# Down products of the last two planes by token halves, and a new order of the jobs

## The edit

In the last piece the down products of planes 6 and 7 are no longer the jobs `fa6` and `fa7`, each over all four tiles, but `fb0` (both planes, tiles 0 and 1, bank `f0`) and `fb1` (both planes, tiles 2 and 3, bank `f1`). VectorE's addition of each half waits for its own job. The first half of the last piece is normalised by ScalarE (`nd0`, `fin0`) and the second by VectorE (`fl1`). VectorE's last jobs stand as `ef0 ef1 bs1 bs0 fl1 nd0`, where they stood as `ef0 bs0 ef1 fl0 bs1 fl1`. The whole lists `ORDER` and `BANKS` are replaced: all pieces keep their jobs, in another sequence and with other banks.

```diff
 ORDER = """
-za1.0 za0.0 z1.0 idb.0 z0.0 ez1.0 ez0.0 za1.1 h0.0 h1.0 eh0.0 d0.0 x0.0 za0.1 eh1.0 d1.0 x1.0 xa.0 cen.0 xb.0 exa.0 mwk0.0 exb.0 mwk1.0 emk0.0 z1.1
...
-c5.3 conv4.3 c6.3 silu1.3 conv5.3 ab0.3 ab1.3 conv6.3 c7.3 big1.3 silu2.3 conv7.3 ab2.3 sj6.3 big2.3 sj7.3 tq6.3 fin0.2 tq7.3 bf.3 rm6.3 mx.3 rm7.3
-emx.3 amx.3 sc2.3 sl.3 fs.3 ys0.3 ys1.3 yr0.3 ys2.3 yr1.3 fa0.3 fa1.3 yx6.3 yr2.3 fa2.3 nd1.2 yx7.3 fa3.3 yz6.3 fa4.3 yz7.3 fa5.3 fin1.2 fa6.3 fa7.3
-ef0.3 bs0.3 ef1.3 rr0.3 fl0.3 bs1.3 rr1.3 fl1.3
+za0.0 za1.0 z1.0 z0.0 ez1.0 ez0.0 za0.1 h0.0 h1.0 eh0.0 d0.0 x0.0 za1.1 eh1.0 d1.0 x1.0 xa.0 cen.0 xb.0 exa.0 mwk1.0 exb.0 mwk0.0 emw1.0 emk1.0 z1.1
...
+conv5.3 ab1.3 c6.3 big1.3 silu2.3 conv6.3 c7.3 ab2.3 conv7.3 big2.3 sj7.3 sj6.3 tq7.3 bf.3 fin1.2 tq6.3 rm7.3 mx.3 rm6.3 emx.3 amx.3 sc2.3 nd0.2
+fin0.2 sl.3 fs.3 ys0.3 ys1.3 yr0.3 ys2.3 yr1.3 fa0.3 fa1.3 yx6.3 yr2.3 fa2.3 yx7.3 fa3.3 yz6.3 fa4.3 yz7.3 fa5.3 fb0.3 fb1.3 ef0.3 ef1.3 bs1.3 bs0.3
+rr1.3 fl1.3 rr0.3 nd0.3 fin0.3
 """.split()
...
             def store(half, it):
-                sp.wait_ge(*made(f"fl{half}" if it == LAST else f"fin{half}", it))
+                sp.wait_ge(*made("fl1" if (half, it) == (1, LAST) else f"fin{half}", it))
...
             def down(m, it):
-                pe.wait_ge(*made(f"yz{m}" if it == LAST and m >= 6 else f"yr{m // 2}", it))
+                pe.wait_ge(*made(f"yr{m // 2}", it))
                 for n in range(TILES[it]):
                     last = nc.tensor.matmul(ps(f"f{n // 2}", it)[:, (n % 2) * D:(n % 2 + 1) * D], yq[:, m, n * P:(n + 1) * P],
                                             w2q[:, m, :], start=False, stop=(m == NM - 1 and n % 2 == 1))
                 over(last, f"fa{m}", it)
+
+            def down_half(half, it):
+
+                for m in (6, 7):
+                    pe.wait_ge(*made(f"yz{m}", it))
+                    for n in (2 * half, 2 * half + 1):
+                        last = nc.tensor.matmul(ps(f"f{half}", it)[:, (n % 2) * D:(n % 2 + 1) * D], yq[:, m, n * P:(n + 1) * P],
+                                                w2q[:, m, :], start=False, stop=(m == NM - 1 and n % 2 == 1))
+                over(last, f"fb{half}", it)
...
             def ef(half, it):
                 job, h1 = f"f{half}", h1s[it % 2]
-                dve.wait_ge(*made("fa7", it))
+                dve.wait_ge(*made(f"fb{half}" if it == LAST else "fa7", it))
                 dve.wait_ge(inv2_made, it + 1)
```

More of the change, by code:

```diff
@@ L51 @@
 ORDER = """
-za1.0 za0.0 z1.0 idb.0 z0.0 ez1.0 ez0.0 za1.1 h0.0 h1.0 eh0.0 d0.0 x0.0 za0.1 eh1.0 d1.0 x1.0 xa.0 cen.0 xb.0 exa.0 mwk0.0 exb.0 mwk1.0 emk0.0 z1.1
-emw1.0 emk1.0 emw0.0 pmw0.0 mrv1.0 ez1.1 pmw1.0 mrv0.0 emr1.0 emv1.0 pmk0.0 mgg.0 emv0.0 emr0.0 z0.1 pmk1.0 ws.0 pmr0.0 w1.0 pmv0.0 ez0.1 k.0 ew1.0
-pmr1.0 pmv1.0 emg1.0 w2.0 emg0.0 r.0 ew2.0 pmg1.0 pmg0.0 h1.1 ek.0 er.0 ed.0 wp.0 sp.0 v1.0 eh1.1 kda.0 h0.1 kdb.0 a0.0 v0.0 kdc.0 a1.0 ev0.0 g1.0
-eh0.1 kdd.0 a2.0 wq.0 za1.2 a3.0 za0.2 ea.0 eg1.0 ev1.0 at.0 g0.0 eat.0 sb.0 sa.0 cp.0 d1.1 eg0.0 d0.1 o1.0 cs.0 x1.1 x0.1 o0.0 eo1.0 ov1.0 pw1.0 xa.1
@@ L56 @@
[L56 to L79, removed]
@@ L80 @@
-c0.3 rr1.2 tu1.3 eu5.3 tu2.3 conv0.3 rr0.2 c1.3 tu3.3 eu6.3 nd0.2 c2.3 u7.3 conv1.3 eu7.3 c3.3 conv2.3 tu7.3 silu0.3 tu4.3 tu5.3 conv3.3 c4.3 tu6.3
-c5.3 conv4.3 c6.3 silu1.3 conv5.3 ab0.3 ab1.3 conv6.3 c7.3 big1.3 silu2.3 conv7.3 ab2.3 sj6.3 big2.3 sj7.3 tq6.3 fin0.2 tq7.3 bf.3 rm6.3 mx.3 rm7.3
-emx.3 amx.3 sc2.3 sl.3 fs.3 ys0.3 ys1.3 yr0.3 ys2.3 yr1.3 fa0.3 fa1.3 yx6.3 yr2.3 fa2.3 nd1.2 yx7.3 fa3.3 yz6.3 fa4.3 yz7.3 fa5.3 fin1.2 fa6.3 fa7.3
-ef0.3 bs0.3 ef1.3 rr0.3 fl0.3 bs1.3 rr1.3 fl1.3
+za0.0 za1.0 z1.0 z0.0 ez1.0 ez0.0 za0.1 h0.0 h1.0 eh0.0 d0.0 x0.0 za1.1 eh1.0 d1.0 x1.0 xa.0 cen.0 xb.0 exa.0 mwk1.0 exb.0 mwk0.0 emw1.0 emk1.0 z1.1
@@ new lines @@
+emw0.0 emk0.0 pmw0.0 pmk1.0 mrv0.0 ws.0 pmk0.0 z0.1 pmw1.0 mrv1.0 ez0.1 k.0 emr0.0 idb.0 pmr0.0 emr1.0 w1.0 emv0.0 pmr1.0 emv1.0 mgg.0 ew1.0 ek.0
+pmv0.0 w2.0 emg1.0 r.0 ew2.0 emg0.0 pmv1.0 pmg1.0 wp.0 v1.0 er.0 pmg0.0 ed.0 ez1.1 v0.0 sp.0 kda.0 ev1.0 g0.0 za0.2 eg0.0 kdb.0 ev0.0 kdc.0 a0.0 a1.0
+g1.0 kdd.0 a2.0 wq.0 h1.1 a3.0 za1.2 ea.0 eg1.0 eh1.1 at.0 h0.1 eat.0 sb.0 sa.0 cp.0 eh0.1 d1.1 o0.0 x1.1 d0.1 o1.0 x0.1 eo0.0 ov0.0 pw0.0 xa.1 eo1.0
+cs.0 ov1.0 pw1.0 n0.0 xb.1 exa.1 mrv0.1 exb.1 n1.0 mwk1.1 emv0.1 emr0.1 t0.0 emw1.1 pmr0.1 t1.0 emk1.1 z1.2 et1.0 pmv0.1 et0.0 yg1.0 yg0.0 mwk0.1
@@ new lines @@
+ez1.2 pmw1.1 yh.0 emw0.1 pmk1.1 emk0.1 mrv1.1 y0.0 pmw0.1 emv1.1 emr1.1 pmk0.1 y1.0 l0.0 pmr1.1 w1.1 l1.0 lr0.0 r.1 ew1.1 nb0.0 lr1.0 ln0.0 pmv1.1 k.1
+er.1 nb1.0 am0.0 ln1.0 mgg.1 am1.0 ek.1 xq0.0 w2.1 emg0.1 xq1.0 z0.2 sp.1 ew2.1 pmg0.1 qt0.0 qt1.0 ed.1 v1.1 eqt0.0 kda.1 ez0.2 u0.0 u1.0 v0.1 eqt1.0
+kdb.1 eu0.0 ev1.1 u2.0 eu1.0 u3.0 ev0.1 kdc.1 u4.0 eu2.0 a0.1 eu3.0 u5.0 a1.1 eu4.0 emg1.1 u6.0 eu5.0 tu0.0 kdd.1 tu1.0 c0.0 a2.1 eu6.0 conv0.0 pmg1.1
+tu2.0 c1.0 tu3.0 c2.0 a3.1 conv1.0 c3.0 u7.0 ea.1 g0.1 conv2.0 silu0.0 eu7.0 conv3.0 at.1 ab0.0 h0.2 eat.1 silu1.0 sa.1 ab1.0 tu5.0 g1.1 sb.1 big1.0
@@ new lines @@
+tu4.0 tu6.0 c4.0 o0.1 eg1.1 conv4.0 c5.0 eg0.1 o1.1 conv5.0 eo0.1 c6.0 ov0.1 silu2.0 h1.2 conv6.0 pw0.1 eo1.1 ov1.1 tu7.0 za0.3 pw1.1 c7.0 ab2.0
+conv7.0 eh1.2 n0.1 silu3.0 z0.3 big2.0 eh0.2 n1.1 ab3.0 d1.2 t1.1 big3.0 t0.1 za1.3 et1.1 d0.2 et0.1 bf.0 yg1.1 yg0.1 mx.0 x1.2 yh.1 emx.0 y0.1 sc2.0
+x0.2 s2.0 l0.1 xa.2 ys0.0 lr0.1 y1.1 nb0.1 exa.2 ys1.0 ln0.1 ys2.0 yr0.0 fs.0 mwk1.2 ys3.0 yr1.0 fa0.0 emk1.2 yr2.0 fa1.0 l1.1 fa2.0 yr3.0 fa3.0 am0.1
+fa4.0 ez0.3 fa5.0 lr1.1 emw1.2 fa6.0 pmk1.2 fa7.0 mwk0.2 ef1.0 pmw1.2 ef0.0 z1.3 emk0.2 bs0.0 pmk0.2 bs1.0 xb.2 ez1.3 rr0.0 mrv1.2 emw0.2 exb.2 rr1.0
@@ new lines @@
+xq0.1 nb1.1 nd1.0 nd0.0 mrv0.2 pmw0.2 emr1.2 ln1.1 k.2 emr0.2 am1.1 qt0.1 ek.2 pmr0.2 emv1.2 w1.2 xq1.1 emv0.2 mgg.2 pmr1.2 ew1.2 fin1.0 w2.2 emg1.2
+pmv1.2 h1.3 ew2.2 emg0.2 pmv0.2 qt1.1 r.2 pmg1.2 eh1.3 fin0.0 pmg0.2 v0.2 er.2 ed.2 sp.2 eqt0.1 v1.2 eqt1.1 d1.3 ev0.2 kda.2 u0.1 u1.1 eu0.1 u2.1
+eu1.1 u3.1 kdb.2 ev1.2 u4.1 eu2.1 h0.3 eu3.1 kdc.2 tu0.1 eh0.3 u5.1 eu4.1 a0.2 c0.1 u6.1 tu1.1 kdd.2 eu5.1 u7.1 c1.1 tu2.1 conv0.1 a1.2 c2.1 a2.2
+eu6.1 d0.3 tu3.1 eu7.1 a3.2 conv1.1 c3.1 tu4.1 ea.2 x0.3 tu5.1 c4.1 tu6.1 conv2.1 silu0.1 at.2 g1.2 x1.3 conv3.1 eat.2 c5.1 tu7.1 g0.2 sb.2 sa.2
@@ new lines @@
+conv4.1 c6.1 o1.2 silu1.1 conv5.1 c7.1 o0.2 eo1.2 conv6.1 eg1.2 ab0.1 ov1.2 xb.3 eo0.2 conv7.1 pw1.2 xa.3 ab1.1 ov0.2 silu2.1 big1.1 eg0.2 exa.3 pw0.2
+n1.2 ab2.1 mwk1.3 silu3.1 big2.1 mwk0.3 exb.3 n0.2 ab3.1 emw0.3 t1.2 big3.1 t0.2 et0.2 pmw0.3 emk0.3 et1.2 mrv1.3 bf.1 yh.2 yg1.2 mx.1 yg0.2 pmk0.3
+emr1.3 y0.2 emx.1 pmr1.3 emw1.3 emk1.3 fs.1 y1.2 pmw1.3 emv1.3 l0.2 pmk1.3 mrv0.3 l1.2 lr0.2 w1.3 sc2.1 emr0.3 s2.1 ew1.3 nb0.2 pmr0.3 k.3 ln0.2 ys0.1
+pmv1.3 ys1.1 yr0.1 r.3 ek.3 emv0.3 lr1.2 yr1.1 ys2.1 pmv0.3 fa0.1 er.3 fa1.1 ys3.1 yr2.1 fa2.1 w2.3 nb1.2 am0.2 yr3.1 fa3.1 fa4.1 ln1.2 sp.3 fa5.1
@@ new lines @@
+xq0.2 fa6.1 am1.2 fa7.1 ew2.3 qt0.2 ef1.1 v1.3 bs1.1 eqt0.2 v0.3 ef0.1 rr1.1 ed.3 xq1.2 kda.3 u0.2 ev0.3 qt1.2 eu0.2 u1.2 mgg.3 eqt1.2 nd1.1 kdb.3
+eu1.2 u2.2 ev1.3 u3.2 eu2.2 a0.3 eu3.2 u4.2 kdc.3 fin1.1 u5.2 tu1.2 eu4.2 a1.3 eu5.2 tu0.2 kdd.3 u6.2 c0.2 a2.3 c1.2 conv0.2 u7.2 eu6.2 a3.3 eu7.2
+bs0.1 tu2.2 ea.3 tu3.2 c2.2 at.3 emg0.3 rr0.1 c3.2 conv1.2 pmg0.3 tu4.2 eat.3 tu5.2 c4.2 sa.3 sb.3 conv2.2 silu0.2 o1.3 emg1.3 conv3.2 pmg1.3 tu6.2
+eo1.3 o0.3 ab0.2 ov1.3 nd0.1 conv4.2 pw1.3 c5.2 g0.3 silu1.2 conv5.2 eo0.3 c6.2 yh.3 ov0.3 fin0.1 tu7.2 n1.3 pw0.3 g1.3 ab1.2 conv6.2 c7.2 n0.3 eg0.3
@@ new lines @@
+conv7.2 silu2.2 t1.3 t0.3 eg1.3 big1.2 et1.3 et0.3 yg1.3 ab2.2 yg0.3 silu3.2 big2.2 y0.3 ab3.2 y1.3 big3.2 l0.3 bf.2 lr0.3 l1.3 mx.2 nb0.3 emx.2 lr1.3
+ln0.3 sc2.2 nb1.3 am0.3 ln1.3 s2.2 fs.2 ys0.2 xq0.3 ys1.2 qt0.3 yr0.2 eqt0.3 ys2.2 fa0.2 yr1.2 fa1.2 ys3.2 u0.3 yr2.2 fa2.2 am1.3 fa3.2 yr3.2 fa4.2
+fa5.2 xq1.3 fa6.2 eu0.3 qt1.3 fa7.2 eqt1.3 u1.3 ef1.2 u2.3 eu1.3 ef0.2 u3.3 eu2.3 u4.3 bs1.2 eu3.3 u5.3 eu4.3 tu0.3 bs0.2 rr1.2 tu1.3 c0.3 tu2.3 eu5.3
+conv0.3 u6.3 rr0.2 c1.3 tu3.3 eu6.3 conv1.3 u7.3 c2.3 eu7.3 conv2.3 c3.3 tu5.3 silu0.3 tu4.3 tu7.3 conv3.3 c4.3 tu6.3 ab0.3 conv4.3 c5.3 silu1.3 nd1.2
@@ L138 @@
 BANKS = """
-01234501340140132403150421530405341324134124312345142345263745610742673463715630421537423160753462352041732051462354126735461754606720316450
-713524056247052642051307246374610327467454230623750142306754635737563475634375637546
+01234510341034102314032410325130513541351341534510343045316704316742367453601472563125052374165752440250324651340275314567304526735463710521
+430520134041367605240210524365017436574656425307214563027637454654763547637534657436
 """
@@ L635, in _ @@
                       "at": sums_to_tokens, "mx": largest_to_tokens, "yh": residual, "fs": down_first, "fa": down, "wp": weight_sums, "cp": column_sums,
-                      "s2": lambda it: spread_scale("s2", it), "sl": lambda it: spread_scale("sl", it), "tq": plane_to_tokens}
```

(1 more changed line is left out.)

## The program it belongs to

```python
def act_quant(x):
    scale = 127.0 / jnp.clip(jnp.max(jnp.abs(x), axis=-1, keepdims=True), 1e-05)
    return jnp.clip(jnp.round(x * scale), -128, 127) / scale
...
h = tokens(x)                      # patches @ W1, silu, @ W2
h = layernorm(h + attention(h))    # gated recurrent attention over 16 tokens
u = bit_linear(h, w1)              # 256 -> 1024, quantised
u = silu(conv1d(u))                # depthwise, three taps along the tokens
h = layernorm(h + bit_linear(u, w2))   # 1024 -> 256, quantised
```

## The kernel as it stood

| | before |
|---|---|
| time, median of 3 runs | 298.98 us (298.58 to 300.39) |
| the profiled execution's own time | 298.93 us |
| its span in the trace | 297.0 us |
| TensorE busy | 259.4 us, 87% of the span |
| VectorE busy | 232.8 us, 78% |
| ScalarE busy | 178.3 us, 60% |
| GpSimd busy | 77.6 us, 26% |
| mean granted clock of TensorE | 0.947 |

### Its profile

One profiled execution on the slowest core, in us unless ns is written; L12 is line 12 of the kernel. 1 busy time (PEld: TensorE's weight loads), 2 busy tenths in 40 slices (PEclk: granted clock), 3 DMA queues, 4 the chain that ended last, 5 costly groups with the idle time before them and its releaser, 6 DMA issues.

```text
span 297.0 us, 4116 instructions
## 1 busy us (share of the span) xinstructions
PE 259.4 (87%) x1319; PEld 147.8 (50%) x1319; DVE 232.8 (78%) x449; ACT 178.3 (60%) x280; POOL 77.6 (26%) x72
## 2 busy tenths in 40 slices
PE   8999999999999999999899996899799964970660
PEld 2443446365556467576345675445249652650450
DVE  0006769985868998988937999999999989599865
ACT  1112051272259799935367998418889985899360
POOL 1000690005770402201782004173203602010001
PEclk9999999999999999999899998999999997898577
DMA  7789030030003000000000000000010010000001
GB/s 201 271 308 405 23 106 0 0 109 0 0 3 106 2 0 0 0 3 0 0 38 36 0 2 2 0 2 0 1 38 0 1 38 0 0 3 0 35 35 71
DMA packets 5188, 13.67 MB, mean 46 GB/s; under 512 B 752, under 2 KB 2096, under 8 KB 4784
## 3 DMA queue, kind: packets, MB, share of 16 engines
q1 hardware_dynamic: 3872, 12.13, 11.6%
q10 hardware_dynamic: 1296, 1.29, 1.3%
HBM read 11.32 MB, written 2.10 MB: 45 GB/s over the span
## 4 chain that ended last, share of the span: by engine, by line
PE 61%; DVE 14%; issue 12%; ACT 8%; DMA 2%; POOL 0%; ACTq 0%; POOLq 0%; DVEq 0%
PE bank L375 17%; PE bank L388 13%; PE bank L515 5%; PE bank L475 5%; PE bank L576 5%; PE bank L493 4%; PE bank L585 4%; DVE y L1116 3%; DVE mix L914 2%; DMA tokw_sb<-in_tokw 2%; ACT xw L823 2%; ACT y L809 2%; DVE tops L1074 2%; PE bank L429 1%; PE bank L614 1%
## 5 line engine op out<-in xcount | busy, mean ns | idle before, releaser
L1175 POOL TENSOR_TENSOR mix<-mix,h 128x512 f32<-128x512 f32 x40 | 51.2, 1304 | 68.9 <-DVE mix L914 68.7
L388 PE MATMUL bank<-xT,tokw_sb 128*128 128x512 f32 x96 | 44.1, 602 | 0.5 <-DMA tokw_sb<-in_tokw 0.5
L1192 POOL TENSOR_TENSOR rs<-mv,cst 128x2 f32<-128x2 f32 x16 | 12.2, 763 | 86.3 <-DVE mv L1015 86.0
L914 DVE SCALAR_TENSOR_TENSOR mix<-bank,col,delta 128x512 f32<-128x512 f32 x40 | 27.9, 742 | 7.3 <-PE bank L375 4.7
L375 PE MATMUL bank<-mix,attw_sb 128*128 128x512 f32 x64 | 30.8, 606 | 0.2
L388 PEld LDWEIGHTS bank<-xT,tokw_sb 128*128 128x128 f32 x96 | 17.6, 192 | 23.1 <-issue 20.3
L1185 POOL TENSOR_TENSOR ostd<-ovar,cst 128x8 f32<-128x8 f32 x8 | 13.1, 1642 | 60.5 <-DVE ovar L992 60.3
L800 ACT ACTIVATE y<-bank,col 128x512 f32<-128x512 f32 x32 | 23.8, 779 | 0.8 <-PE bank L585 0.8
L1064 DVE SCALAR_TENSOR_TENSOR y<-bank,col,y 128x480 f32<-128x480 f32 x32 | 23.0, 718 | 1.1
L1061 DVE SCALAR_TENSOR_TENSOR y<-bank,col,y 128x480 f32<-128x480 f32 x32 | 22.8, 712 | 0.8 <-ACT y L800 0.7
L656 ACT ACTIVATE ut<-bank,inv 128x512 f32<-128x512 f32 x32 | 21.2, 695 | 3.2 <-PE bank L576 3.2
(11 more groups left out here) (137 smaller groups left out, 498.4 us busy)
## 6 DMA issues: line engine op xcount, KB each, us to landing
xT<-in_x SPq DMA_DIRECT2D x6, 768.0 KB, 4.4
y<-in_ffw SPq DMA_DIRECT2D x2, 1024.0 KB, 9.0
out_dram<-h SPq DMA_DIRECT2D x8, 256.0 KB, 2.0
xT<-in_x SPq DMA_DIRECT2D x6, 256.0 KB, 6.2
attw_sb<-in_attw SPq DMA_DIRECT2D x1, 1088.0 KB, 6.4
tokw_sb<-in_tokw ACTq DMA_DIRECT2D x6, 128.0 KB, 6.4
tokw_sb<-in_tokw ACTq DMA_DIRECT2D x1, 256.0 KB, 6.8
cst<-in_consts ACTq DMA_DIRECT2D x1, 210.0 KB, 6.7
```

The lines of the kernel that those rows point to most:

```text
L388: last = nc.tensor.matmul(ps(f"z{j}", it)[:, 0:c], tokw_sb[:, t, j * P:(j + 1) * P], xT[:, t, 0:c], start=(t == 0), stop=(t == KT - 1))
L914: nc.vector.scalar_tensor_tensor(out=mix[:, 2 * PLANE[name] + j, 0:t], in0=ps(f"m{name}{j}", it)[:, 0:t], scalar=col[:, c:c + 1], in1=delt ...
L1175: nc.gpsimd.tensor_tensor(mix[:, n, 0:c], mix[:, n, 0:c], h0s[it % 2][:, j, 0:c], ALU.add).then_inc(made(f"pm{name}{j}", it)[0], 1)
```

## Expected

TensorE was taken as full from 150 to 180 us, then VectorE, with the tail ending the kernel. 298.98 less 0.45 (tail) less 0.4 (order) gave about 298.1 us, 8 times in 10 between 295.2 and 301.6 us.

## Timing with the edit

The edit cost 1.7% of the run time.

| | before | after |
|---|---|---|
| time, median | 298.78 us (296.85 to 300.39, 4 runs) | 303.25 us (301.92 to 306.09, 4 runs) |
| ratio to the kernel before | | 1.0166, 95% interval 1.0115 to 1.0217 |
| the profiled execution's own time | 298.93 us | 304.05 us |
| its span | 297.0 us | 302.2 us |
| TensorE busy | 259.4 us | 265.3 us |

The kernel became 1.7% slower. A ratio leaves out runs that lie over 1.5% above the fastest of the same kernel, and a median does not, so a ratio can differ a little from the quotient of two medians.

What follows compares the result with a forecast made beforehand.

Steps and rivals of the forecast that it cites:

- A new order can only win or lose the idle time left by whichever engine is full: Whole kernel: each piece's work stays the same, so reordering moves only idle time, about 1.4 us of VectorE at 180 to 225.
- a small gain of 0.4 us: Stretch where VectorE is full: the new order moves the same jobs by a few places in each piece, gaining 0.4 us.
- The tail: Kernel's end: first bank complete four down products (0.64 us) earlier, one VectorE subtraction (0.73 us) given away; gain about 0.45 us.
- The strongest way to the other side: Between 180 and 225 us: new order holds VectorE up while TensorE waits, adding 3.5 us, 302.5 us; slower by over 1%: 0.14.

## Looking back

### Why the prediction was wrong

The forecast was 298.1 us, and 303.25 us were measured, 1.7% over the kernel before. The main cause of the slowdown is the granted clock of TensorE (the share of its full 2.4 GHz at which it may run). The new order does the value products of the last piece (3.67 us) 15 us earlier than the old one did (at 209.79 us against 224.75). They had covered the time in which VectorE and ScalarE spread the attention's coefficients. TensorE now waits 2.07 us there, the granted clock falls from 1.00 to 0.50, and it stays low from 227 to 237 us: the weighted values take 3.65 and 3.51 us instead of 1.90 and 1.97, and the gates start 3.9 us later relative to the job ahead of the wait. Nine products of zeros put into that wait, 2.10 us of useless work, brought the kernel from 1.0166 of the old time to 1.0044. Leaving out 6 of the 8 value products in the old kernel, which opens two waits of 1.28 and 0.89 us at the same place, made it slower, by a ratio of 1.0045 (1.0004 to 1.0086).

Point by point:

- "A new order can only win or lose the idle time left by whichever engine is full", about 1.4 us: this is the step that failed. It takes the length of every job as fixed. The order also sets when TensorE waits, and with that how long its products take. TensorE was busy 265.3 us for the products that had taken 259.4.
- In the stretch where VectorE is full, from 180 us on, a small gain of 0.4 us was forecast. The sums' transposition of the last piece did start 0.57 us earlier, with 3.67 us of value products already done. But VectorE idled more between 180 and 225 us, 1.83 us instead of 1.43, and the trace of the kernel before has one fall of the clock there that the other has not (mean 0.94 from 180 to 210 us, and 1.00 in the kernel as changed). So a gain by the order is possible and not shown, and it is too small to matter.
- The tail, in which VectorE's first addition no longer waits for the last four down products, was forecast to gain 0.45 us: right in mechanism. With the tail changed alone in the old kernel, VectorE's first addition came 0.52 us earlier after the first rounding (forecast: 0.64), and from the first rounding to the end took 12.04 us instead of 12.68, a gain of 0.64 us. In the kernel as changed it was 0.27 us, with the 24 down products taking 4.56 us against 4.19, as the clock came back to 1.00 some 0.8 us later in the tail. The whole time with the tail alone had a ratio of 1.0021 (0.9987 to 1.0055), so no gain of the kernel by it is shown.
- The strongest way to the other side was put at 302.5 us, near the 303.25 us measured, but in the wrong place and by the wrong cause: VectorE held up between 180 and 225 us. There TensorE idled less, 2.95 us instead of 6.72, as the 3.67 us of value products now ran there. That the time came near is luck.
- Not in the prediction at all: the centring of plane 7 now stands behind a silu and plane 7 is taken before plane 6, so that ScalarE waits 0.90 us for the last convolution. With these jobs in the old sequence the stretch took 8.53 us instead of 9.52; the whole time with that alone (ratio 1.0159, 1.0108 to 1.0209) shows no gain. Zeros and this sequence together gave a ratio of 0.9997 (0.9967 to 1.0027), so these two causes account for the loss within the measurement.

What the other falls cost can be read from the traces. The output products took 5.39 us at a mean clock of 0.68 where they had taken 3.69, but nearly all of it is hidden: from their start to the largest of a token took 7.93 us, and 7.78 us in the kernel with the value products put back, where they took 3.72 us. From there to the first centring it took 13.86 us, against 13.02 in the kernel before. With the zeros in place, in the same order, it was 12.88 us. The mean clock of this stretch was 0.73 to 0.75 in all three, but in the kernel as changed the time at 0.50 came later, so that the 20 down products in it took 3.88 us instead of 2.90 with the zeros. So these 0.8 us hang on when the clock falls and not on the order of the jobs here. What decides that moment stays open.

### What to carry to other kernels

When jobs are reordered, ask of each wait of TensorE what had covered it before, above all of the last stage in which products wait for a chain of VectorE and ScalarE. Work moved ahead of such a wait is not saved: here 3.67 us of products done early cost 3.9 us later, and putting them back merely opened another hole about 13 us earlier, where they had been taken away. Read the granted clock by short stretches before trusting the durations of a trace in a new order; and where no real work fits in a wait, products of zeros are a cheap test of whether the clock is the cause.

### What the runs showed of the hardware

- In the kernel as changed the granted clock fell to 0.50 at a wait of 2.07 us and was back at 1.00 only at about 237 us, though TensorE worked without a break from 227.29 us on. The Trainium skill, "TensorE: Matmul & The Clock Gate", section "A second HAM failure mode: psum-queue depth-cycling", tells of a kernel in which short idles between groups of products make the clock go back and forth. The trace agrees in so far as the falls at about 227, 244 and 254 us each come at the end of a wait (2.07, 2.27 and 1.16 us); that the cycling through PSUM banks has a part in it, as in the kernel told of there, no run here shows.
- The same wait need not have the same end. Ahead of the output products TensorE waited 2.62 us in two kernels: with the zeros the clock then fell (0.50 from 241 us) and the products took 5.41 us; with the value products put back it stayed at 1.00 and they took 3.72 us. At 150 us the kernel as changed and the one with zeros have the same order and the same wait of 2.20 us: the mean clock of the next 5 us was 0.71 in one and 1.00 in the other.
- Within one kernel the slower runs mostly had the lower mean clock. The kernel as changed ran from 301.92 to 306.09 us (mean clock 0.943 down to 0.916), the one with values left out from 297.88 to 303.32 us (0.947 to 0.930), the one with zeros from 297.50 to 302.78 us (0.959 to 0.932), and the one with zeros and the old convolution order from 296.69 to 299.05 us (0.959 to 0.942). So filling this one hole did not by itself narrow the spread. The Trainium skill, "TensorE: Matmul & The Clock Gate", section "Part 1: The HAM clock gate", says of the clock's rise at the start of a stream of products that its moment varies from run to run; here whole falls come and go, as at 150 us.
- ScalarE and VectorE kept their durations throughout (1.04 to 1.10 us for the sizes of two planes, 0.71 or 0.72 us for half a convolution), whatever TensorE's clock was.
